# One transformer block with modulation: the opening of the kernel rearranged

**Trace summary.** One profiled execution on the slowest core, in us unless ns is written; L12 is line 12 of the kernel. 1 busy time (PEld: TensorE's weight loads), 2 busy tenths in 40 slices (PEclk: granted clock), 3 DMA queues, 4 the chain that ended last, 5 costly groups with the idle time before them and its releaser, 6 DMA issues.

```text
span 180.1 us, 4551 instructions; the slowest of 8 cores (176.1 to 180.1 us)
## 1 busy us (share of the span) xinstructions
PE 164.9 (92%) x1716; PEld 118.1 (66%) x1724; DVE 107.9 (60%) x367; ACT 90.2 (50%) x253; POOL 42.1 (23%) x76
## 2 busy tenths in 40 slices
PE   6389699999999999999999999999989979968991
PEld 2135379889898988978888888888555433424450
DVE  3157997989999898864434246000675855546432
ACT  3047657777797979694546565455320033322000
POOL 4131402727282654715051410000000000000000
PEclk9978999999999999999999999999999997998598
DMA  4898973030303213040000000001999129950003
GB/s 78 243 289 299 265 254 116 5 116 4 116 5 116 75 49 120 2 120 0 0 0 0 4 2 0 0 0 35 284 303 384 53 51 269 332 170 4 0 4 116
DMA packets 10998, 19.29 MB, mean 107 GB/s; under 512 B 1456, under 2 KB 8032, under 8 KB 10592
## 3 DMA queue, kind: packets, MB, share of 16 engines
q1 hardware_dynamic: 10624, 18.74, 33.1%
q10 hardware_dynamic: 352, 0.25, 0.6%
HBM read 18.47 MB, written 0.52 MB: 105 GB/s over the span
## 4 chain that ended last, share of the span: by engine, by line
PE 88%; DVE 6%; issue 3%; ACT 1%; DVEq 0%
PE ps_f L840 33%; PE ps_o L840 10%; PE ps_s L840 10%; PE ps_v L840 9%; PE ps_t L840 9%; PE ps_qk L840 8%; PE ps_t L927 4%; PE ps_f L927 2%; PE ps_v L1089 1%; DVE low_ge L1604 1%; PE ps_qk L927 1%; DVE nibble L1600 1%; PE ps_t L1245 0%; DVE high L1640 0%; DVE qk_rot L1380 0%
## 5 line engine op out<-in xcount | busy, mean ns | idle before, releaser
L676 ACT ACTIVATE ps_f<-ps_f 128x512 f32<-128x512 f32 x31 | 18.1, 583 | 20.8 <-PE ps_f L840 20.8
L840 PE MATMUL ps_f<-h_hi,pat_hi 128*128 128x512 f32 x62 | 24.6, 398 | 0.0
L840 PE MATMUL ps_f<-h_hi,pat_lo 128*128 128x512 f32 x62 | 24.3, 391 | 0.0
L840 PE MATMUL ps_f<-h_lo,pat_hi 128*128 128x512 f32 x62 | 24.2, 390 | 0.0
L840 PE MATMUL ps_t<-filler,ones_b 128*128 128x512 bf16 x54 | 19.7, 441 | 2.2 <-issue 0.8
L580 POOL TENSOR_TENSOR rstd<-var_eps,nhalf 128x1 f32<-128x1 f32 x16 | 8.8, 549 | 27.1 <-DVE var_eps L1277 27.1
L840 PEld LDWEIGHTS ps_f<-h_hi,pat_lo 128*128 128x128 f32 x62 | 11.6, 188 | 2.5
L840 PEld LDWEIGHTS ps_f<-h_hi,pat_hi 128*128 128x128 f32 x62 | 11.7, 188 | 2.4
L840 PEld LDWEIGHTS ps_f<-h_lo,pat_hi 128*128 128x128 f32 x62 | 11.7, 188 | 2.2
L802 ACT ACTIVATE low_lt<-low_ge 128x256 bf16<-128x256 bf16 (+5 forms) x13 | 4.5, 349 | 14.3 <-DVE low_ge L1604 14.3
L1338 DVE TENSOR_TENSOR blocks<-ps_s,later_sb 128x512 f32<-128x512 f32 x16 | 10.2, 681 | 0.6 <-PE ps_s L840 0.6
(11 more groups left out here) (254 smaller groups left out, 397.7 us busy)
## 6 DMA issues: line engine op xcount, KB each, us to landing
wp_own<-wp_t SPq DMA_DIRECT2D x7, 512.0 KB, 3.5
wp_over<-wp_t SPq DMA_DIRECT2D x1, 2560.0 KB, 12.7
pat_raw<-pat_t SPq DMA_DIRECT2D x1, 2048.0 KB, 10.3
wp_over<-wp_t SPq DMA_DIRECT2D x1, 2048.0 KB, 18.7
outpat_sb<-outpat SPq DMA_DIRECT2D x1, 2048.0 KB, 15.5
wmod_sb<-wmod SPq DMA_DIRECT2D x1, 1024.0 KB, 10.5
wout_sb<-wout_t SPq DMA_DIRECT2D x1, 1024.0 KB, 10.0
wmod_sb<-wmod SPq DMA_DIRECT2D x1, 512.0 KB, 8.0
```

What stands on the lines that cost most here:

```text
L676: act.activation(group_bank(n)[:, :], group_bank(n)[:, :], ACT.Gelu, accum_out=acc[:, b, j, half:half + 1]).then_inc(gelu_done, 1)
L840: return pe.matmul(out_ap, lhsT, rhs, start=start, stop=stop, skip_group_check=True)
```

**Old kernel.**

| | before |
|---|---|
| time, median of 3 runs | 181.98 us (181.22 to 183.03) |
| the profiled execution's own time | 181.99 us |
| span of its slowest core | 180.1 us (all cores 176.1 to 180.1) |
| TensorE busy | 164.9 us, 92% of the span |
| VectorE busy | 107.9 us, 60% |
| ScalarE busy | 90.2 us, 50% |
| GpSimd busy | 42.1 us, 23% |
| TensorE busy in 0 to 12, 12 to 20, 20 to 28 us | 6.84, 6.76, 7.60 us |
| VectorE busy in the same stretches | 3.72, 6.41, 7.86 us |
| granted TensorE clock in them | 0.97, 0.83, 1.00 of full speed |
| chain that ended last, by engine | PE 88%, DVE 6%, issue 3%, ACT 1% |

**Reference program.**

```python
def reference(x, c, Wmod, Wq, Wk, Wv, Wo, Wg1, Wg2, ln_w, ln_b, ...):
    sa, ca, ga, sb, cb, gb = six parts of silu(c) @ Wmod     # 256 features each
    ga, gb = sign(ga) * max(|ga|, 0.25), sign(gb) * max(|gb|, 0.25)
    h = layernorm(x) * (1 + ca) + sa
    q, k, v = rope(silu(h @ Wq)), rope(silu(h @ Wk)), h @ Wv     # 16 heads of 16
    out = tril(q @ k.T) @ v                 # linear attention, causal, no softmax
    out = out * sigmoid(h @ Wg1 @ Wg2)
    x = x + ga * (layernorm(out) * ln_w + ln_b) @ Wo
    h = layernorm(x) * (1 + cb) + sb
    # three rounds: gelu of a product, its largest eighth kept
    # (2048 input patterns, mean over the sequence; 1024 process; 2048 output)
    return x + gb * ffn(h)                  # one row per sequence
```

**Patch.**

- Modulation: the first part comes out of TensorE as four columns (weights `wmod`, moving `silu_c`), written straight to where features lie on partitions. The copy, the transpose and one memset go. Its load is two transfers, one for each half of the rows.
- Constants: the identity and the selectors are one transfer, cosine and sine another, later one; wv and wg1 are joined on the host into one array.
- ScalarE no longer rounds wq and wk in one piece ahead of the tiles: VectorE rounds wq (before the modulation is read), ScalarE wk after `hT` of tile 0. The subtraction for the low parts is in three pieces. ScalarE also runs a Silu ahead of its first Tanh; its result is overwritten.
- The products for q and k go through their terms in another order, with the low weights last. The idle matmuls are 12, 5 and 6 in place of 14 and 12.
- Statistics of tiles 2 and 3 move from step 2 to step 3, those of 4 and 5 from step 3 to step 4, those of 6 and 7 to the end of step 4; the preparation of the gate matrix wg2 (four VectorE instructions) moves from step 2 to step 3. The rest of the modulation on TensorE moves behind the first terms of the next tile's q and k.

```diff
-IDLE_FIRST = 14
-IDLE_SECOND = 12
+CONST = P + 4
+IDLE_FIRST = 12
+IDLE_SECOND = 5
+IDLE_THIRD = 6
 TAIL_CONSTS = 5
...
@@ -171,7 +173,6 @@
         cth = place("cth", [P, KT, B])
         silu2 = place("silu2", [P, KT, B])
         silu_c = place("silu_c", [P, KT, B])
-        mod_first = place("mod_first", [P, P])
...
             sp.dma_start(x_all[:, 0:1, :], x_rows[:, 0:1, :]).then_inc(x_first_in, 16)
-            sp.dma_start(wmod_sb[:, :, 0:FREE], wmod_rows[:, :, 0:FREE]).then_inc(wmod_in, 16)
+            for k in range(KT):
+                sp.dma_start(wmod_sb[:, k, 0:FREE], wmod_rows[:, k, 0:FREE]).then_inc(wmod_in[k], 16)
             for i, w in enumerate((wq, wk)):
-                sp.dma_start(w_raw[:, :, i * E:(i + 1) * E], w.rearrange("(k p) n -> p k n", p=P)).then_inc(wqk_in, 16)
+                sp.dma_start(w_raw[:, :, i * E:(i + 1) * E], w.rearrange("(k p) n -> p k n", p=P)).then_inc(wqk_in[i], 16)
             sp.dma_start(x_all[:, 1:2, :], x_rows[:, 1:2, :]).then_inc(x_in[0], 16)
-            sp.dma_start(w_raw[:, :, 2 * E:3 * E], wv.rearrange("(k p) n -> p k n", p=P)).then_inc(wvg_in, 16)
-            sp.dma_start(w_raw[:, :, 3 * E:WCOLS], wg1.rearrange("(k p) n -> p k n", p=P)).then_inc(wvg_in, 16)
+            sp.dma_start(w_raw[:, :, 2 * E:WCOLS], wvg.rearrange("(k p) n -> p k n", p=P)).then_inc(wvg_in, 16)
+            sp.dma_start(first_sb[:, CONST:FIRST], first_c[:, CONST:FIRST]).then_inc(trig_in, 16)
+            sp.dma_start(wg2_raw[:], wg2).then_inc(wg2_in, 16)
             sp.dma_start(wmod_sb[:, :, FREE:6 * E], wmod_rows[:, :, FREE:6 * E]).then_inc(wmod_rest_in, 16)
...
                     wait(pool, qk_ps, t - 1)
                     wait(pool, v_ps, t - 1)
                     pool.tensor_tensor(h_lo[:, t % 2], hT[:, t % 2], h_hi[:, t % 2].bitcast(F32), ALU.subtract).then_inc(h_lo_ready, 1)
+                    if t == 0:
+                        x_power(1)
 
 
                 t = tiles(step, 5)
...
             act.dma_start(cT[:], c_t.rearrange("p (k b) -> p k b", b=B)).then_inc(c_in, 16)
-            act.dma_start(first_sb[:], first_c).then_inc(const_in, 16)
-            act.dma_start(wg2_raw[:], wg2).then_inc(wg2_in, 16)
+            act.dma_start(first_sb[:, 0:CONST], first_c[:, 0:CONST]).then_inc(const_in, 16)
             act.wait_ge(c_in, 16)
+            act.activation(silu2[:], cT[:], ACT.Silu)
             act.activation(cth[:], cT[:], ACT.Tanh, scale=0.5).then_inc(cth_ready, 1)
 
-            act.wait_ge(wqk_in, 16 * 2)
-            act.activation(w_hi[:, :, 0:QK], w_raw[:, :, 0:QK], ACT.Copy).then_inc(w_hi_ready, 1)
             act.wait_ge(const_in, 16)
             act.wait_ge(mod_ready, 2)
 
@@ -699,8 +704,10 @@
                                               scale=modT[:, 1, k, 0:1], bias=modT[:, 0, k, 0:1])
                     last.then_inc(hT_ready, 1)
                     if t == 0:
-                        act.wait_ge(wvg_in, 16 * 2)
-                        act.activation(w_hi[:, :, QK:WCOLS], w_raw[:, :, QK:WCOLS], ACT.Copy).then_inc(w_hi_ready, 1)
+                        act.wait_ge(wqk_in[1], 16)
+                        act.activation(w_hi[:, :, E:QK], w_raw[:, :, E:QK], ACT.Copy).then_inc(wk_hi_ready, 1)
+                        act.wait_ge(wvg_in, 16)
+                        act.activation(w_hi[:, :, QK:WCOLS], w_raw[:, :, QK:WCOLS], ACT.Copy).then_inc(wv_hi_ready, 1)
 
 
...
             run_idle(IDLE_FIRST)
-            pe.wait_ge(silu_c_ready, 1)
-            pe.wait_ge(wmod_in, 16)
-            pe.wait_ge(mod_zeroed, 1)
-            for k in range(KT):
-                for c in range(4):
-                    last = mm(ps_s[0][32 * c:32 * c + B, 0:P], silu_c[:, k, :], wmod_sb[:, k, c * P:(c + 1) * P],
-                              k == 0, k == KT - 1)
-            last.then_inc(mod_ps, 1)
-            pe.wait_ge(const_in, 16)
-            pe.wait_ge(mod_rows_ready, 1)
-            pe.transpose(ps_s[1][:, 0:P], mod_first[:], ident).then_inc(modT_ps, 1)
-
             def rest_of_modulation():
 
                 pe.wait_ge(wmod_rest_in, 16)
-                pe.wait_ge(mod_zeroed, 2)
+                pe.wait_ge(mod_zeroed, 1)
...
+            for k in range(KT):
+                pe.wait_ge(wmod_in[k], 16)
+                for c in range(4):
+                    last = mm(ps_s[1][:, c:c + 1], wmod_sb[:, k, c * P:(c + 1) * P], silu_c[:, k, :], k == 0 and c == 0, k == KT - 1)
+            last.then_inc(mod_ps, 1)
+            run_idle(IDLE_THIRD)
+
+            terms = [(h, w, k) for h, w in ((h_hi, w_hi), (h_lo, w_hi), (h_hi, w_lo)) for k in range(KT)]
             for step in range(STEPS):
 
...
                 t = tiles(step, 2)
-                if t is not None:
+                if t:
                     pe.wait_ge(xh_ready, t + 1)
                     wait(pe, hT_ready, t)
                     wait(pe, qkT_ready, done(step - 1, 3))
                     turn(xh[:, t % 2, :], KT).then_inc(xT_ps, 1)
+
+
+                t = tiles(step, 3)
+                if t is not None:
                     if t == 0:
-                        run_idle(IDLE_SECOND)
-
-
-                t = tiles(step, 3)
-                if t is not None:
-                    if t == 0:
-                        pe.wait_ge(w_ready, 2)
+                        pe.wait_ge(wv_hi_ready, 1)
+                        pe.wait_ge(w_ready, 3)
...
 
-                if step == 3:
-                    rest_of_modulation()
-
-
                 t = tiles(step, 3)
...
                     if t == 0:
-                        pe.wait_ge(w_ready, 1)
+                        pe.wait_ge(wq_hi_ready, 1)
+                        pe.wait_ge(wk_hi_ready, 1)
                     pe.wait_ge(h_hi_ready, t + 1)
                     wait(pe, rot_ready, t)
                     qk_terms(t, 0, 2)
@@ -1066,10 +1069,17 @@
                 ffn(step, 2)
 
 
+                if step == 3:
+                    rest_of_modulation()
+
+
                 t = tiles(step, 2)
                 if t is not None:
                     pe.wait_ge(h_lo_ready, t + 1)
-                    qk_terms(t, 2, len(terms)).then_inc(qk_ps, 1)
+                    qk_terms(t, 2, 4)
+                    if t == 0:
+                        pe.wait_ge(w_ready, 2)
+                    qk_terms(t, 4, len(terms)).then_inc(qk_ps, 1)
 
 
...
             dve.memset(idle_w[:], 1.0).then_inc(idle_set, 1)
-            dve.memset(ps_s[0][:, 0:P], 0.0).then_inc(mod_zeroed, 1)
...
 
+            dve.wait_ge(wqk_in[0], 16)
+            dve.tensor_copy(w_hi[:, :, 0:E], w_raw[:, :, 0:E]).then_inc(wq_hi_ready, 1)
             dve.wait_ge(mod_ps, 1)
-            dve.tensor_copy(mod_first[:], ps_s[0][:, 0:P]).then_inc(mod_rows_ready, 1)
-            dve.wait_ge(modT_ps, 1)
-            by_feature = ps_s[1][:, 0:P].rearrange("p (k x) -> p k x", x=32)
             for i, (k, plus) in enumerate(((0, 0.0), (2, 1.0))):
-                dve.tensor_scalar(modT[:, i], by_feature[:, k:k + 2, 0:B], plus, None, ALU.add).then_inc(mod_ready, 1)
-
-            x_statistics(1)
-            dve.wait_ge(w_hi_ready, 1)
-            dve.tensor_tensor(w_lo[:, :, 0:QK], w_raw[:, :, 0:QK], w_hi[:, :, 0:QK].bitcast(F32),
-                              ALU.subtract).then_inc(w_ready, 1)
+                dve.tensor_scalar(modT[:, i], ps_s[1][:, k:k + 2].unsqueeze(2), plus, None, ALU.add).then_inc(mod_ready, 1)
+
+            def low_weights(cols):
+
+                dve.tensor_tensor(w_lo[:, :, cols], w_raw[:, :, cols], w_hi[:, :, cols].bitcast(F32),
+                                  ALU.subtract).then_inc(w_ready, 1)
+
+            dve.wait_ge(wq_hi_ready, 1)
+            low_weights(slice(0, E))
+
+            def expand_wg2():
+
+
+                dve.wait_ge(const_in, 16)
+                dve.wait_ge(wg2_in, 16)
+                dve.tensor_copy(wg2_hi[:], wg2_raw[:]).then_inc(wg2_steps, 1)
+                dve.wait_ge(wg2_steps, 1)
+                dve.tensor_tensor(wg2_lo[:], wg2_raw[:], wg2_hi[:].bitcast(F32), ALU.subtract).then_inc(wg2_steps, 1)
+                dve.tensor_scalar(wg2_his[:], wg2_hi[:].bitcast(F32), evenodd[0:3 * HD, 0:1], None, ALU.mult).then_inc(wg2_steps, 1)
+                dve.wait_ge(wg2_steps, 3)
+                dve.scalar_tensor_tensor(out=wg2_x[:], in0=wg2_lo[:], scalar=evenodd[0:3 * HD, 1:2], in1=wg2_his[:],
+                                         op0=ALU.mult, op1=ALU.add).then_inc(wg2_steps, 1)
 
             def mask(t, i):
...
                     if t == 0:
-                        dve.wait_ge(w_hi_ready, 2)
-                        dve.tensor_tensor(w_lo[:, :, QK:WCOLS], w_raw[:, :, QK:WCOLS], w_hi[:, :, QK:WCOLS].bitcast(F32),
-                                          ALU.subtract).then_inc(w_ready, 1)
-                        dve.wait_ge(w_ready, 2)
+                        x_statistics(1)
+                        dve.wait_ge(wk_hi_ready, 1)
+                        low_weights(slice(E, QK))
+                        x_normalise(1)
```

(56 more changed lines are left out.)

**Predicted.** Bound first by the wait for modulation weights, then by VectorE: 3.45 us gained at the first rotation, less 1.44 and up to about 1.0, leaves about 1.6. From 181.98 us that gave 180.4 us, range 178.5 to 182.2.

**After the run.** Change in run time: -1.2%.

| | before | after |
|---|---|---|
| median of all executions | 182.96 us (20) | 182.0 us (20) |
| ratio, 95% interval | | 0.9875 (0.9832 to 0.9917) |
| the same kernel a second time, in a later run | 182.5 us (13) | 180.87 us (5), ratio 0.9895 (0.9836 to 0.9954) |

The change makes the kernel 1.25% faster, about 2.3 us (0.0125 x 182.96). The ratio leaves disturbed executions out and the medians of the first line do not, so the ratio is the better number; the profiled execution of after was itself one in which one die ran slower.

What follows compares the result with a forecast made beforehand.

Steps and rivals of the forecast that it cites:

- A lead gained before 20 us is kept unless VectorE spends it.: From about 20 us TensorE is nearly always busy, so an earlier lead should last to the end unless VectorE spends it.
- The load of the modulation weights hardly moves.: Kernel's opening: the load of the modulation weights, read by TensorE at 9.30 us, was expected to hardly move.
- the sum: Lead of 3.45 us at the first qk_rot, less 1.44 (gate matrix) and up to about 1.0 (statistics).
- First q and k products 2.5 to 3 us earlier.: Opening on TensorE: without copy, transpose and longer idle run, with eight column products, about 2.5 to 3 us earlier.
- rope_s 2.45 us earlier, first rotation 3.45.: VectorE's remaining work holds first rope_s: 14.8 instead of 17.25 us; without statistics between, first qk_rot comes 3.45 us earlier.
- The gate matrix costs 1.44 us in the next step.: Step 3, which VectorE fills, gets 1.44 us more; 2.0 us of lead are left at the next rotation.
- One more set of statistics costs up to 1.0 us and the next step hides part.: Step 4 gets about 1.0 us more statistics; lasting 8.82 us, it is long enough to hide part.
- forecast 1.0 to 2.0 us, middle 1.6: Lead left after the extra work in steps 3 and 4: 1.0 to 2.0 us, middle about 1.6.
- The strongest way to the other side, 182.9 us.: Steps 3 and 4 wait fully on VectorE, weights land later: 3.45 becomes 1.5, less 1.44 and 1.0, ending at 182.9 us.

Runs made afterwards that it cites:

- the new opening alone: Kernel after with later tiles' statistics, gate matrix and rest of the modulation back in their old places, against the kernel before: ratio 1.0031 (0.9992 to 1.0070).
- the deferral alone: Kernel before with only the later tiles' statistics and the gate matrix moved a step later: ratio 1.013 (0.981 to 1.045).

**Why the prediction was right.**

**The main cause.** The kernel is 1.25% faster because its first rotated tile reaches TensorE 3.9 us earlier, and a part of that lead is kept. The first `qk_rot` starts at 19.08 us before and at 15.17 after, in the mean of 8 cores. The cores that keep the full clock up to 45 us give back 2.2 us over the next three tiles; at the eighth rotation they are 1.6 us ahead of the mean of before (five cores; 1.15 on four in a second execution of the kernel after). The other cores fall to the lower clock behind the first rotation and lose more, so that in the mean of all eight cores 0.6 us stay there (0.7 in the second execution). Another 0.6 us of the mean span lies behind the eighth rotation (103.5 us from there to the end before, 102.9 after, in both executions), where both kernels do the same work and the cores take 101.4 to 104.8 us by their clock; that the change causes this part is not shown.

It takes both parts of the change. With the new opening alone the ratio was 1.003 (0.999 to 1.007): TensorE waited 2.1 to 2.5 us for the first rotation, and 7 of 8 cores lost the full clock behind it. With the deferral alone no gain was seen (1.013, 0.981 to 1.045; the eighth rotation at 74.80 us on the four cores that kept the full clock, against 74.86 in the mean of before). With both TensorE waits 1.2 us, and the ratio was 0.9875 and, repeated, 0.9895.

Point by point:

- *A lead gained before 20 us is kept unless VectorE spends it.* Right for the cores that kept the full clock: from the third rotation to the eighth the distance changes by 0.3 us only, 35.49 to 74.86 before and 34.17 to 73.24 after. The condition was incomplete, as the clock spends it too: one core of after that fell to the lower level from about 22 us had its third rotation at 37.43 us, 3 us behind the others.
- *The load of the modulation weights hardly moves.* Missed: it had landed at 8.1 us before and at 7.1 after in the mean of the cores (7.5 in the second execution). With the tables back in the early transfer of the constants it was 7.9. Little of that reached the modulation, so the sum took no harm: modT was written at 9.62 us before and at 9.29 after, as the column products take 1.84 us on TensorE and stand behind idle matmuls. Without the idle matmuls around them modT came at 8.69.
- *First q and k products 2.5 to 3 us earlier.* A little too much: 13.26 to 11.03 in the mean of the cores, 2.2 us. The prediction took them from the slowest core, where they began at 14.86 behind idle matmuls at the low clock. What brought them forward was mainly the step from modT to h_hi: with wq and wk rounded in one piece again h_hi came 1.2 us later, the eighth rotation 0.7 us later, and the ratio was 0.996.
- *rope_s 2.45 us earlier, first rotation 3.45.* Measured 2.74 and 3.9 in the mean. VectorE's list did hold it, as said. (2.40 less two passes of 0.69 is 1.02, the statistics; the 1.4 of the prediction is the two passes alone, and from rope_s to the rotation after takes 1.46.)
- *The gate matrix costs 1.44 us in the next step.* Measured 1.63 from the first rotation to the second (7.58 to 9.21 us on full-clock cores). Part of the rest may be that VectorE now gets to the statistics of tiles 2 and 3 before their data: 0.62 us of waiting for that transfer on one of these cores.
- *One more set of statistics costs up to 1.0 us and the next step hides part.* Measured 0.92 (8.83 to 9.75 us), hardly hidden there, but 0.31 us came back one tile later. Of the forecast 1.0 to 2.0 us, middle 1.6, there were 1.6 and 1.15 left on full-clock cores at the eighth rotation, and 0.6 and 0.7 in the mean of all eight, below the forecast.
- *The strongest way to the other side, 182.9 us.* It did not come about: the last rounding of weights started at 11.42 us in the mean, before at 12.94. With the tables back in the early transfer it was at 12.15, so later tables are about half of that; the share of the joined transfer of wv and wg1 was not tested.

**What the sum left out** is the clock, and the time at which the later tiles' data lands. It treated the two halves of the change as terms that add, and they don't. By its own terms the deferral alone gives about nothing (1.44 and 1.0 us taken out of one place and put into another) and the opening alone about 1.0 us (2.45 less 1.44); neither measured faster than the kernel before. With the opening alone rope_s did start 0.9 us earlier, but the first rotation only 0.4, because VectorE then waited up to 1.28 us for the load of tiles 2 and 3, and behind TensorE's wait the clock took the rest. That the time came out near the forecast is in part luck: the measured 2.3 us are above the forecast 1.6, and the interval of the ratio (1.5 to 3.1 us) just holds it.

How much of the gain is order of work and how much clock is not settled. In one comparison the mean core span fell by 1.75 us (178.64 to 176.89) while the mean granted clock rose by 0.0074 (0.9750 to 0.9824). At the 96 to 109 us per unit of clock by which spans differ within each of the two kernels, that is an estimated 0.7 to 0.8 us, which leaves about 1.0 us for the order of work. Cores at 0.995 or more differ by only 0.4 us (175.90 to 175.49), and the one core of before that kept its clock had its eighth rotation at 73.72 us, 0.5 behind the mean of after's five. But these are few cores, and that one core could also start early (h_hi at 11.44 us, against 12.45 in the mean).

**What to carry to other kernels.**

Ask of a wait ahead of a dense stretch not only how long it is but what TensorE does in it. With the statistics and the gate matrix in their old steps, TensorE waited 3.6 to 5.1 us ahead of the first turn; with the rest of the modulation ahead of the turn as well, it waited 2.1 to 2.5 us. Of 8 cores 8 and 7 then ran part of what followed at half rate. Where it waited 1.2 to 1.5 us (two executions of the kernel after, one with wq and wk rounded in one piece, one with the constants in one transfer) one to four did. The same half rate ahead of that point, while other engines were the limit, cost about 1.0 us up to the first rotation, in the kernel without idle matmuls around the modulation, and nothing that showed at the eighth. Moving VectorE's work out of the way of the first product for TensorE can pay even if the work only lands later, and parts of a change should be tried together as well as alone. For a weight that is split in high and low parts, order the pieces so that the first tile waits only for what its first product reads; that was worth 1.2 us at the first tile's h_hi, 1.05 at its rotation and 0.7 at the eighth rotation.

**What the runs showed of the hardware.**

- With the statistics and the gate matrix back in their old steps, TensorE's wait ahead of the first turn, filled with 15 idle matmuls or left empty, decided the clock behind it: none of 8 cores low against all 8. Four 128x128 turns took 0.66 us at the full level and 1.11 at the low one.
- The low stretch differs from core to core in one execution: with the new opening alone, two cores with waits of 2.48 and 2.52 us went opposite ways and ended 5.7 us apart.
- A power of one element per partition on GpSimd (whose spans are rough) took 0.56 us for the first tile, beside small work on VectorE, and 1.47 us in before while VectorE subtracted the 1024 columns of w_lo; in after, beside a subtraction of 512 columns, 0.95.
- With a Silu ahead of ScalarE's first Tanh, one table load at the start served both, and the second load of 1.28 us (at 12.6 to 14.3 us before) is gone. The first rope_s of before started later than its end on all eight cores, so it was not what the rotation waited for.
